# Rotary embedding by products across partitions, and score tiles of two neighbouring distances and four keys

**Profile.** The page is one execution under the profiler, slowest core; times in us unless marked ns, Lnnn a source line. Parts: engine busy times, 40 slices in busy tenths (PEclk is TensorE's granted clock), DMA queues, the critical chain, the costliest instruction groups (busy, mean ns, idle before and its releaser), DMA issues.

```text
span 2573.7 us, 32155 instructions; the slowest of 8 cores (2564.2 to 2573.7 us)
## 1 busy us (share of the span) xinstructions
PE 2432.7 (95%) x13172; PEld 1187.6 (46%) x13172; DVE 750.7 (29%) x1117; ACT 368.9 (14%) x466; POOL 81.9 (3%) x159
## 2 busy tenths in 40 slices
PE   3898888898699999999999999999999999999999
PEld 2445556545534444444444444444444444444444
DVE  3633433335531240142125013311511240142013
ACT  4524445303300000000000000000000000000000
POOL 0000000000000000000000000000000000000000
PEclk9999999999899999999999999999999999999999
DMA  9401111451264334434433543444344434434415
GB/s 224 149 9 34 26 34 27 100 134 38 40 112 82 72 68 82 77 67 78 82 66 68 96 77 63 82 82 70 77 75 77 73 71 82 71 73 78 79 40 155
DMA packets 35423, 198.96 MB, mean 77 GB/s; under 512 B 4754, under 2 KB 5010, under 8 KB 17042
## 3 DMA queue, kind: packets, MB, share of 16 engines
q0 software_dynamic: 21440, 160.44, 34.5%
q1 hardware_dynamic: 13842, 36.48, 4.4%
HBM read 348.95 MB, written 8.39 MB: 139 GB/s over the span
## 4 chain that ended last, share of the span: by engine, by line
PE 88%; DVE 5%; DMA 3%; issue 3%; ACT 1%; DVEq 0%; SPq 0%; ACTq 0%
PE PS L707 47%; PE PS L725 23%; PE PS L498 4%; PE PS L607 3%; DMA AR<-x_perm 3%; PE PS L475 2%; PE PS L463 2%; PE PS L536 2%; PE PS L524 2%; PE PS L683 1%; DVE AR L811 1%; DVE AR L803 1%; DVE AR L1004 1%; PE PS L621 1%; PE PS L452 0%
## 5 line engine op out<-in xcount | busy, mean ns | idle before, releaser
L707 PE MATMUL PS<-AR 128*128 128x512 bf16 x5632 | 1219.4, 379 | 0.8 <-DVE AR L1004 0.8
L707 PEld LDWEIGHTS PS<-AR 128*128 128x128 bf16 x5632 | 550.7, 98 | 666.6 <-issue 4.7
L725 PE MATMUL PS<-AR 128*128 128x512 bf16 x2816 | 620.1, 379 | 3.5 <-DVE AR L1017 3.5
L1017 DVE TENSOR_TENSOR AR<-PS,AR 128x1024 bf16<-128x1024 f32 x88 | 107.8, 1225 | 1106.4 <-ACT AR L1152 1106.4
L725 PEld LDWEIGHTS PS<-AR 128*128 128x128 bf16 x2816 | 271.0, 98 | 337.8 <-issue 19.9
L1152 ACT ACTIVATE AR<-PS 128x1024 bf16<-128x1024 f32 x88 | 90.0, 1023 | 1671.7 <-PE PS L707 1671.7
L1029 DVE SCALAR_TENSOR_TENSOR AR<-PS,AR 128x512 f32<-128x512 f32 x256 | 191.7, 749 | 310.9 <-PE PS L725 310.9
L1087 ACT ACTIVATE AR<-PS,AR 128x896 bf16<-128x896 f32 (+7 forms) x196 | 149.3, 784 | 167.4 <-PE PS L524 160.2
L1004 DVE TENSOR_TENSOR AR<-PS,AR 128x1024 bf16<-128x1024 f32 x128 | 150.2, 1215 | 6.4 <-PE PS L683 6.4
L498 PE MATMUL PS<-AR 128*128 128x512 bf16 x512 | 133.5, 386 | 15.2 <-DVE AR L839 7.6
L607 PE MATMUL PS<-AR 128*128 128x512 bf16 x512 | 117.0, 391 | 3.3 <-DVE AR L867 2.2
(11 more groups left out here) (91 smaller groups left out, 735.5 us busy)
## 6 DMA issues: line engine op xcount, KB each, us to landing
AR<-wgu POOLq DMA_DIRECT2D x88, 1024.0 KB, 8.1
AR<-wdn POOLq DMA_DIRECT2D x32, 1408.0 KB, 9.9
AR<-x_perm SPq DMA_DIRECT2D x16, 1024.0 KB, 11.8
AR<-Wq POOLq DMA_DIRECT2D x16, 512.0 KB, 6.1
AR<-Wo POOLq DMA_DIRECT2D x4, 2048.0 KB, 17.0
AR<-x_perm SPq DMA_DIRECT2D x32, 256.0 KB, 3.4
out<-AR SPq DMA_DIRECT2D x32, 256.0 KB, 2.5
AR<-Wv POOLq DMA_DIRECT2D x2, 1024.0 KB, 20.2
```

The costliest lines, as they stand in the source:

```text
L707: ins = nc.tensor.matmul(ps[:, tc * 512:(tc + 1) * 512], GU[n % 3][:, w, hh, :], XG[:, hh * 1024 + tc * 512: hh * 1024 + tc * 512 + 512], ...
L725: ins = nc.tensor.matmul(BANK[4 + k % 4], APR[:, it * 1024 + tt * 128: it * 1024 + tt * 128 + 128], DN[m % 2][:, it, :], start=(it == 0), ...
L1017: ve.tensor_tensor(out=APR[:, cols], in0=psU, in1=APR[:, cols], op=ALU.mult).then_inc(apr_done, 1)
```

**Timings so far.**

| | before |
|---|---|
| time, median of 3 runs | 2573.64 us (2573.44 to 2573.68) |
| profiled execution's own time | 2575.37 us |
| its span on the slowest core | 2573.7 us (cores 2564.2 to 2573.7) |
| TensorE matmuls busy | 2432.7 us (95%), 13172 instructions |
| VectorE busy | 750.7 us (29%) |
| ScalarE busy | 368.9 us (14%) |
| chain that ended last | PE 88%, DVE 5%, DMA 3%, issue 3%, ACT 1% |
| TensorE busy, 200 to 300 us | 85.77 of 100 us, ScalarE 49.43, VectorE 38.59 |
| TensorE busy, 300 to 350 us | 43.24 of 50 us, ScalarE 23.75, VectorE 20.45 |
| TensorE busy, 400 to 450 us | 43.84 of 50 us, ScalarE 24.78, VectorE 18.74 |

**Computes.**

```python
def _apply_rope(x, cos, sin):
    half = x.shape[-1] // 2
    x1, x2 = (x[..., :half], x[..., half:])
    return jnp.concatenate([x1 * cos - x2 * sin, x1 * sin + x2 * cos], axis=-1)

def _L0_attn_ref(x, Wq, Wk, Wv, Wo):
    q, k, v = x @ Wq, x @ Wk, x @ Wv          # reshaped to heads
    q, k = _apply_rope(q, cos, sin), _apply_rope(k, cos, sin)
    scores = einsum('bhqd,bhkd->bhqk', q, k) / sqrt(128) + slopes * min(pos_k - pos_q, 0)
    weights = softmax(where(causal, -inf, scores))
    return einsum('bhqk,bhkd->bhqd', weights, v) @ Wo
```

**Change tried.** The permutation matmul goes. VectorE copies the projection out of PSUM once and multiplies it by the cosines; the product with the sines is made in two instructions, each of which reads 64 partitions and writes the other 64. K units rotate over three banks of PSUM where they had two and a third for the permuted copy. A query unit has four parts, and its bank is free after the copy. A unit that begins in a step now does so behind the product with V, and a finished head's transposed output is copied before the unit's rotary products.

A score tile now holds up to four keys, each with the query blocks at two neighbouring distances: one matmul of 256 columns for each key, and two exponentials, one for each distance. A head with all tiles has 12 tiles, 40 score matmuls and 24 exponentials where it had 16, 72 and 16; over all heads there are 156 tiles for 196, 546 score matmuls for 965, and 306 exponentials for 196. The matmuls with V and the masks stay as many.

```diff
 def _key_tiles(h):
-    for d in range(8):
-        if _SLOPES[h] * max(256 * d - 127, 0) < 150.0:
-            out.append((0, d))
-        if _SLOPES[h] * (256 * d + 1) < 150.0:
-            out.append((8, d))
+    n_own = sum(1 for d in range(8) if _SLOPES[h] * max(256 * d - 127, 0) < 150.0)
+    n_oth = sum(1 for d in range(8) if _SLOPES[h] * (256 * d + 1) < 150.0)
+    for d in range(0, 8, 2):
+        for kb, n in ((0, n_own), (8, n_oth)):
+            if n - d >= 2:
+                for m0 in range(0, 8 - d, 4):
+                    out.append((kb, d, 2, m0, min(m0 + 4, 8 - d)))
+            elif n - d == 1:
+                out.append((kb, d, 1, 0, 8 - d))
+def _keys_at(tile, dd):
+    kb, d, nd, m0, m1 = tile
+    return range(m0, min(m1, 8 - d - dd))
...
         def k_unit(u):
-            if u >= 2:
-                te.wait_ge(k_raw, u - 1)
+            if u >= 3:
+                te.wait_ge(k_raw, u - 2)
...
-        def k_rotate(u):
-            te.wait_ge(k_raw, u + 1)
...
-            nc.tensor.matmul(BANK[6], JROT, RAW[...]).then_inc(k_rot, 1)
...
         def q_part(k):
-                    te.wait_ge(q_sin, n)
+                    te.wait_ge(q_raw, n)
...
-            else:
-                te.wait_ge(q_raw, n + 1)
-                nc.tensor.matmul(QBANK, JROT, RAW[:, c * 512:c * 512 + 512],
-                                 start=True, stop=True).then_inc(q_rot, 1)
...
         def scores(t):
             if t >= 2:
-                te.wait_ge(p_exp, t - 1)
+                te.wait_ge(p_exp, EXPS[t - 1])
-            for j in range(d, 8):
-                key = kv * 2048 + (kb + j - d) * 128
-                ins = nc.tensor.matmul(sc[:, (j - d) * 128:(j - d + 1) * 128], KT[:, key:key + 128],
-                                       QT[i % NQT][:, j * 128:(j + 1) * 128], ...)
+            for m in range(m0, m1):
+                at = (m - m0) * nd * 128
+                key = kv * 2048 + (kb + m) * 128
+                j = m + d
+                n = min(nd, 8 - j) * 128
+                ins = nc.tensor.matmul(sc[:, at:at + n], KT[:, key:key + 128],
+                                       QT[i % NQT][:, j * 128:j * 128 + n], ...)
...
         def weighted_values(t):
-            te.wait_ge(p_exp, t + 1)
+            for dd in range(nd):
+                if len(_keys_at(tile, dd)):
+                    done += 1
+                    te.wait_ge(p_exp, done)
...
         def turn_output(i):
-            te.wait_ge(q_sin, 2 * NH if i >= OT_TAIL else Q_UNTIL[min(OT_STEP[i], NT - 1)] // 5)
+            nq = 2 * NH if i >= OT_TAIL else Q_UNTIL[min(OT_STEP[i], NT - 1)] // 4
+            te.wait_ge(q_raw, nq)
...
         for t in range(NT + 2):
             if t < NT:
                 scores(t)
-                for k in range(Q_UNTIL[t - 1] if t else 10, Q_UNTIL[t]):
-                    if k % 5 == 0 and OT_BEFORE[k] >= 1:
-                        te.wait_ge(ot_done, OT_BEFORE[k])
+                parts = range(Q_UNTIL[t - 1] if t else 8, Q_UNTIL[t])
+                first = next((k for k in parts if k % 4 == 0), Q_UNTIL[t])
+                for k in range(parts.start, first):
                     q_part(k)
             if t >= 2:
                 weighted_values(t - 2)
+            if t < NT:
+                for k in range(first, parts.stop):
+                    if k % 4 == 0 and OT_BEFORE[k] >= 1:
+                        te.wait_ge(ot_done, OT_BEFORE[k])
+                    q_part(k)
             if t in OT_AT:
                 turn_output(OT_AT[t])
...
         def q_rope(n):          # VectorE; k_rope is alike
+            ve.tensor_tensor(out=QCOS, in0=raw, in1=COS2K[:, cols], op=ALU.mult).then_inc(q_cos, 1)
+            ve.tensor_tensor(out=QSIN[0:64, :], in0=raw[64:128, :], in1=SIN2K[64:128, cols],
+                             op=ALU.mult).then_inc(q_sin, 1)
+            ve.tensor_tensor(out=QSIN[64:128, :], in0=raw[0:64, :], in1=SIN2K[0:64, cols],
+                             op=ALU.mult).then_inc(q_sin, 1)
-                ve.tensor_tensor(out=QSIN, in0=QBANK, in1=SIN2K[:, c * 512:c * 512 + 512],
-                                 op=ALU.mult).then_inc(q_sin, 1)
...
         for t in range(NT + 2):          # VectorE's order in a step
+            for n in units[-1:]:
+                q_raw_copy(n)
+            if t in OT_AT:
+                output_turned(OT_AT[t])
             if t >= 2 and t - 1 in T0:
                 normalise(T0.index(t - 1) - 1)
-            if t in OT_AT:
-                output_turned(OT_AT[t])
+            for n in units[-1:]:
+                q_rope(n)
...
         for t in range(NT):              # ScalarE
-            se.activation(PSB[t % 4][:, 0:ncols], PS[t % 2][:, 0:ncols], AF.Exp,
-                          bias=ALIBI[:, col:col + 1], scale=C_SCALE).then_inc(p_exp, 1)
+            for dd in range(nd):
+                n = len(_keys_at(tile, dd))
+                col = HEADS[i] * 16 + kb + d + dd
+                src = PS[t % 2].rearrange("p (m e q) -> p m e q", e=nd, q=128)[:, 0:n, dd, :]
+                dst = PSB[t % 4].rearrange("p (m e q) -> p m e q", e=nd, q=128)[:, 0:n, dd, :]
+                if n:
+                    se.activation(dst, src, AF.Exp, bias=ALIBI[:, col:col + 1], scale=C_SCALE).then_inc(p_exp, 1)
```

More of the change, by code:

```diff
@@ L81, in stage_host @@
         "Sg8": gmask,
-        "JROT": np.block([[np.zeros((64, 64), np.float32), np.eye(64, dtype=np.float32)],
-                          [-np.eye(64, dtype=np.float32), np.zeros((64, 64), np.float32)]]).astype(BF),
     }
@@ L110, in stage_host @@
             "COS2_K": _f32(np.vstack([cosk, cosk])),
-            "SIN2_K": _f32(np.vstack([sink, sink])),
+            "SIN2_K": _f32(np.vstack([sink, -sink])),
             "oth0_valid": np.full((128, 1), float(half), np.float32),
@@ L123 @@
 NT = T0[-1]
-TILES = [(i, kb, d) for i in range(NH) for kb, d in HEAD_TILES[i]]
+TILES = [(i, tile) for i in range(NH) for tile in HEAD_TILES[i]]
+EXPS = [0]
+for _i, _tile in TILES:
+    EXPS.append(EXPS[-1] + sum(1 for dd in range(_tile[2]) if len(_keys_at(_tile, dd))))
+AV_FIRST = {}
+for _t, (_i, _tile) in enumerate(TILES):
+    for _dd in range(_tile[2]):
+        for _m in _keys_at(_tile, _dd):
+            AV_FIRST.setdefault((_i, (_m + _tile[1] + _dd) // 3), (_t, _dd, _m))
 NQT = 4
 def _q_parts_until():
-    marks = [(T0[i] - 3, 10 * (i + 1)) for i in range(1, NH)]
-    until, at = [], 10.0
+    marks = [(T0[i] - 3, 8 * (i + 1)) for i in range(1, NH)]
+    until, at = [], 8.0
     for t in range(NT):
         rates = [(need - at) / (m - t + 1) for m, need in marks if m >= t]
-        at = min(at + max(rates + [0.0]), 10.0 * min(TILES[t][0] + NQT, NH))
+        at = min(at + max(rates + [0.0]), 8.0 * min(TILES[t][0] + NQT, NH))
         until.append(int(at + 0.999))
@@ L148, in _ot_after @@
         parts = Q_UNTIL[min(t, NT - 1)]
-        if nxt < NH and t >= T0[nxt + 1] + 3 and parts % 5 == 0:
+        if nxt < NH and t >= T0[nxt + 1] + 3 and parts % 4 == 0:
             after[t] = nxt
@@ L156 @@
 OT_STEP = {i: t for t, i in OT_AT.items()}
-OT_BEFORE = [sum(1 for t in OT_AT if Q_UNTIL[min(t, NT - 1)] <= k) for k in range(160)]
+OT_BEFORE = [sum(1 for t in OT_AT if Q_UNTIL[min(t, NT - 1)] <= k) for k in range(128)]
 def build():
@@ L179, in build @@
     din("IDN_BF", (128, 128), BF16); din("oth0_valid", (128, 1), F32)
-    din("JROT", (128, 128), BF16)
     out = nc.dram_tensor("out", [TOWN, D], F32, kind="ExternalOutput").ap()
@@ L251, in build @@
     SOFTG = bfv(softg_off, 1024)
-    JROT = bfv(cst(256), 128)
+    cst(256)
     IDNF = f32v(cst(512), 128)
@@ L313, in build @@
     v_mm = sem("v_mm"); v_done = sem("v_done"); v_ones = sem("v_ones"); v_ready = sem("v_ready")
-    k_mm = sem("k_mm"); k_raw = sem("k_raw"); k_rot = sem("k_rot")
+    k_mm = sem("k_mm"); k_raw = sem("k_raw")
     k_cos = sem("k_cos"); k_sin = sem("k_sin"); k_done = sem("k_done")
-    q_mm = sem("q_mm"); q_raw = sem("q_raw"); q_rot = sem("q_rot")
+    q_mm = sem("q_mm"); q_raw = sem("q_raw")
     q_cos = sem("q_cos"); q_sin = sem("q_sin"); q_done = sem("q_done")
@@ L337, in build @@
     down_mm = sem("down_mm"); y_add = sem("y_add")
-    CONSTS = [(JROT, dr["JROT"]),
-              (OTH0, dr["oth0_valid"]), (IDNF, dr["IDN_F32"]),
+    CONSTS = [(OTH0, dr["oth0_valid"]), (IDNF, dr["IDN_F32"]),
               (ONESROW[0:1, :], dr["ones_row"]),
@@ L470, in k_unit @@
                 te.wait_ge(wk_ld[kv], 16)
-            if u >= 2:
-                te.wait_ge(k_raw, u - 1)
+            if u >= 3:
+                te.wait_ge(k_raw, u - 2)
             te.wait_ge(xln_done, 8 * c + 8)
             for hh in range(16):
-                ins = nc.tensor.matmul(BANK[4 + u % 2], WK[:, kv, hh, :],
+                ins = nc.tensor.matmul(BANK[4 + u % 3], WK[:, kv, hh, :],
                                        XLN[:, hh * 2048 + c * 512:hh * 2048 + c * 512 + 512],
@@ L478, in k_unit @@
             ins.then_inc(k_mm, 1)
-        def k_rotate(u):
```

(146 more changed lines are left out.)

**Estimate beforehand.** TensorE was taken to bound the stages that the change touches. Terms: 24 + 5 + 6 (permutation matmuls gone) + 9 + 2 - 6 - 2 = 38 us saved, giving 2536 us, between 2518 and 2556.

**Effect.** The kernel now needs 1.0% less time.

The kernel takes 2547.33 us with the change (before, in the same comparison, 2573.44 us): a ratio of 0.9897, 95% interval 0.9880 to 0.9913, so about 26 us less. The forecast was 2536 us, between 2518 and 2556.

What follows compares the result with a forecast made beforehand.

Steps and rivals of the forecast that it cites:

- First stage, 9 us expected: First stage: sixteen permutation matmuls (3.5 us) and 8.1 us of waits go; of about 12 us, 9 counted as saved.
- Permutation waits of 24 us that should go: Attention: TensorE's waits of 9.2, 4.6 and 10.5 us that hang on the permutation should go, 24 us saved.
- 5 us less of waiting for the copy of the turned output: Attention: of the next unit's projection's 7.6 us wait for the turned output, about 5 go, beginning behind the product with V.
- 2 us for VectorE's other order and fifth product: VectorE: another order of work, with a fifth product for each unit, costs some 2 us.
- 6 us of new waits for ScalarE: Attention: 110 more ScalarE instructions, about 29 us, lie mostly under projection parts; 6 us of new waits counted as cost.
- 2 us for the wider score matmul: Score tiles: a 256-column matmul takes about 108 ns, 128 columns near 56, so 419 pairs save some 2 us.

**Why the prediction was right in direction and range, and its gain too large (38 us for 26).**

The main cause of the 26 us is the removal of the permutation matmul from TensorE's order, and more than half of it came in the first stage, before any score tile: with the rotary part of the change alone, on the old score tiles, the attention started at 178.6 us where it had started at 196.3 (194.3 with the tiles alone, on the same chip as the 178.6), and lasted as long as before (296.2 for 296.4 us). The other 11 us came in the attention (285.2 us), where neither part gave anything alone: the tiles alone made it 6 us longer (302.2).

That the time fell into the range is in part luck, since errors cancelled. The forecast's terms give the rotary part 33 us of the attention and the tiles a loss of 4; the runs give the rotary part alone nothing there and the tiles 11 us beside it, and the first stage gave 5.5 us more than was counted. The attention gained 11 us where the terms add up to 29.

- *First stage, 9 us expected: 14.5 measured.* The mechanism was right: the first permutation of a K unit waited 7.0 us for a copy that stood on VectorE behind statistics of a tile still on its way, and TensorE now goes on. The term was too small because it counted only the K units: it left out the waits of the first two query units (3.6 and 1.0 us before the attention) and the matmuls that ran at half clock after the waits (4.73 and 5.10 us for sixteen, where they take 3.62 at the full clock).
- *Permutation waits of 24 us that should go: this is the step that failed.* Under their names they went, but with the rotary part alone the attention was no shorter for it. The forecast took a wait's releaser for its cause. A turned output must not overwrite the bank before VectorE has read it; it waited 10.5 us for the product with the sines, and with the rotary part alone it waited 10.5 us for the copy, one VectorE instruction as before. With the full change it was 7.1 us. In place of the rest came, with the rotary part alone, waits for the normalisation (12.9 us for 1.0) and for a head's queries (10.2 us inside the stage for 0.6).
- *5 us less of waiting for the copy of the turned output: wrong sign.* TensorE waited 12.7 us for it where it had waited 7.6. The copy stood on VectorE behind the four products of a unit that had ended a step earlier.
- *2 us for VectorE's other order and fifth product: the term most mis-sized.* With a query unit's products merely held back one step on VectorE, behind the next step's copies and normalisation, the attention took 264.5 us instead of 285.2, 20.7 us less, with all instructions kept. So it was the order and not the work, and that is where the missing gain lies: 264.5 us is 32 less than before, where the forecast had 29 for the attention. The waits for the normalisation and the turned output fell from 20.6 us to 5.5, and the granted clock rose from 0.96 to 0.99; with the full change four matmuls had taken 1.91 us instead of 1.03 after a wait of 3.6 us.
- *6 us of new waits for ScalarE: none show.* TensorE waited 1.3 us for exponentials, after 1.7 before. ScalarE's busy time in the attention rose by 14 us (149.3 to 163.2), not 29, since two exponentials in a row overlap: 1.26 us for two of 512 columns that take 0.685 each, 0.15 more than the 1.112 of one of 1024. The Trainium skill, "ScalarE: Activation LUTs", section "What ACT_TABLE_LOAD costs", says that activations in a row overlap by about 93 ns; the trace agrees (2 times 685 less 1260, 110 ns).
- *2 us for the wider score matmul: right that it is little.* Nothing of it can be seen: with 128-column scores put back into the full change the attention took 285.3 us for 285.2. The Trainium skill, "TensorE: Matmul & The Clock Gate", Part 1, gives 55.6 ns between matmuls of 128 columns at full clock; the trace of the kernel before has about 56 (eight in 0.61 us).
- *Not foreseen: that the tiles are worth 11 us beside the rotary part* (296.2 to 285.2). It is not the wider matmul, as the run with 128-column scores shows, and 110 exponentials more are no gain. What a run points to is the schedule: with the rotary part alone and queries due five steps ahead of a head instead of three, the attention took 288.8 us instead of 296.2. The old tiles end a head in steps of one or two keys, shorter than the 3.85 us that VectorE needs for a query unit. That this is the whole of the tiles' 11 us (or of the 21 us that they are worth once the products are held back) was not shown.

**What to carry to other kernels.**

When a wait is taken away, ask what the waiter needs next from the same engine in order; a wait on a shared buffer moves to its next reader and goes only if the reader's work does. An operation moved to an idle engine is not free if that engine runs in order and also serves short requests of the critical engine: put the requests first and the long work behind them. Two changes that set in which step things fall should be timed apart and together, since here 0 and +6 us made -11.

**What the runs showed of the hardware.**

- A VectorE product that reads 64 partitions and writes the other 64 took 687 ns for 512 columns, as long as one over all 128 partitions (689 ns): halves save nothing.
- In this attention a few longer waits of TensorE cost more than many short ones of about the same sum. Before, the stage had 43.3 us of idle time on the core shown, in waits of at most 1.1 us but for one of 2.3 at its end, and a granted clock of 0.99. With the change it had 38.8 us, in waits of up to 3.6 us, and 0.96. With the products held back it had 24.7 us and 0.99 again, and the same instructions were busy for 240.1 us where they had been busy for 248.5.
- No sharp line between harmless and costly waits shows. With the change the lower clock level followed the wait of 3.6 us, one of 1.5 us, and four of the five waits of 2.2 to 2.3 us for the turned output (four projection matmuls in 1.43 to 1.91 us instead of 1.03), but not the remaining one. Before, it came once, from 405 to 410 us (granted clock 0.50), after three waits of 0.7 to 1.0 us that followed closely on each other.
